# Attention loop: reciprocals eight steps behind the sums, merged small transfers, a third bias buffer, and the background fill in 112 pieces

### What does this kernel compute?

```python
scores = jnp.einsum('bhid,bhjd->bhij', q, k) * scale + gated_bias   # 16 heads of 16
attn = jax.nn.softmax(scores, axis=-1)
out = jnp.einsum('bhij,bhjd->bhid', attn, v)
...
x = _layernorm(x + attention(x))
x = _layernorm(x + experts(x))
```

### What does the change do?

The steps at which reciprocals are taken and the result is multiplied move from 29 and 35 to 33 and 40. Four transfers each of the sums and of the reciprocals become one. The product is written into `rcb` itself, so the two `ot` buffers go. The scaled bias has three buffers in place of two. The fill of `xg_d` goes out in 112 transfers of 256 rows, one every nine steps, each with a wait that ties it to the scores.

```diff
-FILL = 7
+FILL = 1
...
-FAR_AT, AV_AT, RAW_AT, INV_AT, END_AT = 6, 10, 25, 29, 35
+FAR_AT, AV_AT, RAW_AT, INV_AT, END_AT = 6, 10, 25, 33, 40
...
-    NG, NFB = 2, 3
+    NG, NFB = 3, 3
...
-        ot = [sb(f"ot{k}", [P, 512]) for k in range(2)]
...
                 sp.wait_ge(raw_done, h + 1)
-                for hh in range(4):
-                    sp.dma_start(sums[32 * hh:32 * hh + 32, :], raw[32 * hh + D:32 * hh + D + 1, :].rearrange("p (q r) -> p q r", r=NR)).then_inc(sums_in, 16)
+                sp.dma_start(sums[:], raw[D:P:32, :].rearrange("p (q r) -> p q r", r=NR)).then_inc(sums_in, 16)
...
                 if h >= 1:
-                    sp.wait_ge(ot_done, h)
-                for hh in range(4):
-                    sp.dma_start(rcb[32 * hh:32 * hh + 32, :], rc_d[h % 2, hh:hh + 1, :].to_broadcast([32, 512])).then_inc(rcb_in, 16)
+                    sp.wait_ge(ot_stored, h * 16)
+                spread = bass.AP(rc_d.tensor, h % 2 * 2048, [[512, 4], [0, 32], [1, 512]])
+                sp.dma_start(rcb[:], spread).then_inc(rcb_in, 16)
...
-                sp.dma_start(ot_d[g, b, :, s * 512:(s + 1) * 512], ot[h % 2][:]).then_inc(ot_stored[h % 2], 16)
+                sp.dma_start(ot_d[g, b, :, s * 512:(s + 1) * 512], rcb[:]).then_inc(ot_stored, 16)
...
-                if x % 64 == 40 and x < NX:
-                    row = x // 64 * (FILL * RT)
+                if x % 9 == 4 and x // 9 < SPARE // RT // FILL:
+                    sp.wait_ge(scores_done, x)
+                    row = x // 9 * (FILL * RT)
                     sp.dma_start(xg_d[row:row + FILL * RT, :].rearrange("(n p k) e -> p n (k e)", p=P, k=2),
                                  fill[:].rearrange("p (o e) -> p o e", o=1).to_broadcast([P, FILL, 2 * XW])).then_inc(filled, 16)
...
             def finish(h):
-                dve.wait_ge(rcb_in, (h + 1) * 64)
-                if h >= 2:
-                    dve.wait_ge(ot_stored[h % 2], h // 2 * 16)
-                dve.tensor_tensor(ot[h % 2][:], raw[:], rcb[:], ALU.mult).then_inc(ot_done, 1)
+                dve.wait_ge(rcb_in, (h + 1) * 16)
+                dve.tensor_tensor(rcb[:], raw[:], rcb[:], ALU.mult).then_inc(ot_done, 1)
```

More of the change, by code:

```diff
@@ L490, in attend @@
         sums_in, recip_done, rc_out, rcb_in, ot_done = (sem(n) for n in ("sums_in", "recip_done", "rc_out", "rcb_in", "ot_done"))
-        ot_stored = [sem("ot_stored0"), sem("ot_stored1")]
+        ot_stored = sem("ot_stored")
         block = es.enter_context(nc.Block())
         QK = 16 * 16
-        assert SPARE // RT // FILL == 16
+        assert SPARE // RT // FILL * 9 <= NX
         def where(x):
@@ L589, in _ @@
                     recips_in(due(x, INV_AT + 3))
-                if x % 64 == 40 and x < NX:
-                    row = x // 64 * (FILL * RT)
+                if x % 9 == 4 and x // 9 < SPARE // RT // FILL:
+                    sp.wait_ge(scores_done, x)
+                    row = x // 9 * (FILL * RT)
                     sp.dma_start(xg_d[row:row + FILL * RT, :].rearrange("(n p k) e -> p n (k e)", p=P, k=2),
                                  fill[:].rearrange("p (o e) -> p o e", o=1).to_broadcast([P, FILL, 2 * XW])).then_inc(filled, 16)
-            for k in range(2):
-                sp.wait_ge(ot_stored[k], 16 * NH // 2)
+            sp.wait_ge(ot_stored, 16 * NH)
         @block.gpsimd
@@ L764, in invert @@
             def invert(h):
-                dve.wait_ge(sums_in, (h + 1) * 64)
+                dve.wait_ge(sums_in, (h + 1) * 16)
                 if h >= 1:
```

### Where does the old version spend its time?

One profiled execution on the slowest core, in us unless ns is written; L12 is line 12 of the kernel. 1 busy time (PEld: TensorE's weight loads), 2 busy tenths in 40 slices (PEclk: granted clock), 3 DMA queues, 4 the chain that ended last, 5 costly groups with the idle time before them and its releaser, 6 DMA issues. The chain is left out here.

```text
span 4023.2 us, 65012 instructions
## 1 busy us (share of the span) xinstructions
PE 3418.4 (85%) x22516; PEld 2193.6 (55%) x22516; DVE 2160.0 (54%) x5133; ACT 2148.5 (53%) x4135; POOL 1325.9 (33%) x1787
## 2 busy tenths in 40 slices
PE   7994989898988889898889898665299999999993
PEld 4552444444444444444444444555278888888882
DVE  5676767777777777776777677345311111111115
ACT  4554877777777777786778777111032222222221
POOL 3333333333333333333333333033522222222221
PEclk9997999999999999998999999877599999999996
DMA  6665243434342433333342422643266656565666
GB/s 206 209 217 97 59 80 60 64 70 81 62 61 60 79 74 56 68 70 68 56 80 61 61 60 63 167 158 121 74 206 193 193 193 193 193 193 193 194 192 208
DMA packets 288057, 481.93 MB, mean 120 GB/s; under 512 B 66050, under 2 KB 172164, under 8 KB 269314
## 3 DMA queue, kind: packets, MB, share of 16 engines
q1 hardware_dynamic: 250114, 425.30, 40.9%
q0 software_dynamic: 26880, 35.87, 4.2%
q10 hardware_dynamic: 10752, 16.78, 1.1%
HBM read 323.47 MB, written 153.89 MB: 119 GB/s over the span
## 5 line engine op out<-in xcount | busy, mean ns | idle before, releaser
L744 DVE CUSTOM_DVE_ANT_0 tot<-sc,gbias 128x1024 f32<-128x1024 f32 x1024 | 1240.9, 1212 | 81.6 <-POOL gbias L612 61.0
L612 POOL TENSOR_SCALAR gbias<-slab_a,gs 128x484 f32<-128x484 f32 x1024 | 700.9, 686 | 1209.6 <-DVE negm L744 1153.3
L798 ACT ACTIVATE probs<-tot,negm 128x640 f32<-128x640 f32 (+2 forms) x1024 | 765.9, 748 | 366.8 <-DVE negm L744 365.9
L645 PE MATMUL sc<-ks,qs 120*128 120x512 bf16 x2048 | 633.0, 391 | 309.3 <-DVE negm L744 265.8
L1306 ACT ACTIVATE f_hid<-f_ph,f_w_up 128x256 f32<-128x256 f32 x576 | 273.3, 474 | 720.9 <-PE f_ph L1267 720.9
L807 ACT ACTIVATE far_t<-fb 128x512 f32<-128x512 f32 (+1 forms) x1024 | 579.6, 566 | 98.3 <-PE fb L682 86.6
L756 DVE COPY near_t<-pb 128x256 f32<-128x256 f32 (+1 forms) x1024 | 397.8, 388 | 233.5 <-PE pb L666 221.9
L1267 PE MATMUL f_ph<-f_xt,f_w_up 128*128 128x256 f32 x2304 | 511.1, 380 | 5.6 <-DMA f_w_up<-in_w_up 4.9
L1279 PE MATMUL f_py<-f_w_down,f_hid 128*128 128x256 f32 x2304 | 509.0, 379 | 0.0
L817 ACT ACTIVATE near_t<-pa 128x256 f32<-128x256 f32 (+1 forms) x1024 | 448.7, 438 | 94.0 <-PE pa L657 68.5
L1267 PEld LDWEIGHTS f_ph<-f_xt,f_w_up 128*128 128x128 f32 x2304 | 439.0, 191 | 66.1 <-DMA f_w_up<-in_w_up 5.3
(11 more groups left out here) (164 smaller groups left out, 2909.4 us busy)
## 6 DMA issues: line engine op xcount, KB each, us to landing
f_w_down<-in_w_down SPq DMA_DIRECT2D x72, 1152.0 KB, 5.3
f_w_up<-in_w_up SPq DMA_DIRECT2D x72, 1028.0 KB, 8.0
xg_d<-fill SPq DMA_DIRECT2D x16, 1820.0 KB, 7.2
ks<-k_d SPq DMA_DIRECT2D x192, 128.0 KB
qs<-q_d SPq DMA_DIRECT2D x192, 128.0 KB
f_xin<-xg_d SPq DMA_DIRECT2D x72, 260.0 KB, 5.2
v_d<-vt SPq DMA_DIRECT2D x16, 1024.0 KB, 6.2
vs<-v_d SPq DMA_DIRECT2D x32, 512.0 KB, 12.3
```

The lines of the kernel that those rows point to most:

```text
L612: pool.tensor_scalar(gbias[x % NG][:, SIDE:SIDE + BAND], slab[:, hh, :], gs[u % 2][:, i, hh:hh + 1], 1.0, ALU.mult, ALU.mult).then_inc(gbi ...
L645: mm = pe.matmul(sc[:, x % 2, c * 512:(c + 1) * 512], qs[u % 2][0:120, hh, i * P:(i + 1) * P], ks[u % 2][0:120, hh, c * 512:(c + 1) * 512] ...
L744: dve.tensor_tensor_reduce(tot[x % 2][:], sc[:, x % 2, :], gbias[x % NG][:, w:w + N], -1.0, 3.0e38, ALU.add, ALU.min, negm[h % 2][:, c:c + ...
L798: act.activation(probs[x % 2][:, 0:hi - lo], tot[x % 2][:, lo:hi], ACT.Exp, bias=negm[h % 2][:, c:c + 1], scale=-1.0).then_inc(near_done, 1)
```

### What were the times without the change?

| what | value |
|---|---|
| time, median of 3 | 4033.2 us (4032.66 to 4035.84) |
| the profiled execution, and its span | 4025.03 us, 4023.2 us |
| PE, DVE, ACT, POOL busy | 85%, 54%, 53%, 33% |
| the attention loop | from about 340 to 2540 us |
| a unit's loads of k and q | 12 of 128 KB |
| of the far rows of q, and the gate | 3 of 64 KB, and 16 KB |
| of v | 512 KB, 12.3 us from issue to landing |
| a background fill | 1820 KB, 16 times, 7.2 us to landing |
| sums, reciprocals to `rcb` | 256 transfers each, 2.1 and 2.0 us to landing |

### What happened to the run time?

The kernel now needs 3.2% less time.

The kernel after takes 3902.3 us (median of 8), the one before, in the same sessions, 4032.0 us: a ratio of 0.9678, with a 95% interval of 0.9666 to 0.9690. The change is worth 130 us, where 251 were forecast (4033 to 3782), and the time lies outside of the range of 3740 to 3865 us.

The account below looks back on a forecast made before the run. PE was taken as busy for 59.45 of a unit's 68.8 us, the rest one stall on the path. 4033 - 273 - 15 + 45 + 10 = 3800 us, less 20 for the clock 3780; predicted 3782, range 3740 to 3865.

Parts of the forecast that it names:

- the cause of the gain: Attention loop: the reciprocal's wait for the sums, queued behind the next unit's loads and v, nearly all goes: 273 us.
- the place of the counter-effect: At a unit's scores: PE would wait for the next unit's q, k and gate loads, 45 us in all.
- What comes back at the scores: q, k and gate loads land at 1270.1 or 1271.5, PE wants them at about 1269.9: 1 to 2 us a unit.
- The stall at the reciprocal: Reciprocal three steps after the sums waits 9.11 us; four more steps remove nearly all, 30 times: 273 us.
- The granted clock: PE, below 1 after each stall: idles less, so its clock stays up, 0.7 us a unit, 20 us gained.
- The third bias buffer: Removes VectorE's 61.0 us of waits on GpSimd; PE mostly busy then, so 15 us counted as gain.
- The small fills: Background fills of 260 KB fall ahead of the sums or v in half of the units: perhaps 10 us of waiting.
- The merged transfers: Transfers of the sums and reciprocals: claimed to be off the path, with no time counted.
- a way to the other side: Stall only moves from reciprocal to scores, fills add about 2 us to each of 30 loads: 4093 us; slower 0.03.

### Why was the prediction wrong?

It had the direction, the cause of the gain and the place of the counter-effect right, and forecast a gain of 251 us for a measured 130. The main cause of the measured outcome: the old stall, VectorE waiting for the sums, ran at the same time as a second wait, that of PE for the next unit's q, k and gate, and once the first was gone the second set the unit. In the trace of the changed kernel PE waits 107.6 us in 30 units for these loads, and with half of the q and k transfers left out, so that they land after 11.5 us and not 18.0, that wait is gone and the kernel takes 3730 us.

Term by term, the forecast's sizes against the traces:

- What comes back at the scores, forecast as 1 to 2 us a unit and 45 us in all: this is the step that failed most. It was 3.6 us a unit, 107.6 us. The forecast took the mean rate of the middle of the load, 126 GB/s, and divided 1.79 MB by it: 14.2 us, and 1.4 us for "some latency". The landing records show 17.9 us, in the kernel before as well as after, so the number could have been read.
- What the division misses is about 3.4 us that do not go with the bytes. With 768 KB fewer the loads landed 6.4 us earlier, which is 122 GB/s for the bytes left out; by an estimate from that, all 1.79 MB need 14.6 us of the 18.0. A part of the rest is the start. A transfer raises its semaphore in several increments, as its parts land; in the unit of the kernel after whose loads start at 1205.07, the first increment arrives 2.0 us after the first issue (1.7 to 2.8 us in the 30 units). Another part is that the DMA engines do not end together. In that unit packets of 512 bytes, the size of v's, move from 13.7 us on, while packets of q and k (2,048 bytes) run until 18.0 us, and v's own 16 increments come in two groups of eight.
- An estimate of that second part: if the three far transfers of 8 partitions each (192 KB) lie on 8 of the 16 engines, these carry 121 KB, not 109, and at a sixteenth of 126 GB/s need 15.7 us, which with the 2.0 us makes 17.7. The same working gives 11.5 us for the half loads, and 11.5 were measured. The Trainium skill says of the engines ("DMA: Bandwidth & Descriptors", section "Why a DMA increments its semaphore by 16 and not by 1") that the number used is the largest, up to 16, that divides the slowest dimensions. The trace agrees in count: 235 increments a unit, which is 13 x 16 for the transfers of all engines and 3 x 9 for the far ones, if each of these shows one for each of its 8 engines and one for the rest. No run changed the far transfers, and the trace does not name the engines, so that the late end comes from them is argued and not shown.
- The stall at the reciprocal, forecast as 273 us gained (30 times the 9.11 us of one unit, where the mean of VectorE's 32 waits is 8.6): VectorE's wait did fall, from 275.1 to 11.6 us. But a launch gets shorter by what PE stands idle less, and PE had work for a while after VectorE stopped: its waits for VectorE fell from 265.8 to 11.7 us, 254 us, where the stall and the bias waits together had been put at 288. The delay alone, without any other part of the change, gave 0.9669 of the time, the whole change 0.9678.
- The granted clock, forecast as 20 us gained: next to nothing was. In one stall of the kernel before, the clock fell to half at 1274.3 us with PE idle until 1278.3, so a good part of the half-clock stretch lay on idle time. Now the wait is shorter, yet the clock still falls in most units, and more of the stretch lies on work. By the clock records of the loop, 246 us were at half the clock before and PE was busy in 121 of them; after it is 184 us, and PE is busy in 130. PE's busy time stayed at 1909 us (1912 before), and it is 1854 us where the loads come early, so the clock cost some 55 us after the change. The forecast's reason holds only for waits that vanish; this one did not. The Trainium skill ("TensorE: Matmul & The Clock Gate", section "What's actually happening") has the clock at 1.2 GHz when the engine has been idle and 2.4 GHz when it has been busy; the trace agrees in the two levels, with 1.03 us for a pair of score matmuls at a granted clock of 0.50 and 0.60 us at 1.00.
- The third bias buffer, forecast as 15 us: alone it is 17 us (0.9955 of the time). On top of the delay it does not show: the delay alone does as well as the whole change, with VectorE still waiting 63.5 us for the bias. That 15 and 17 agree is luck as far as the sum goes, since the two gains do not add up.
- The small fills, forecast as a cost of 10 us: with the large fills put back the ratio was 0.9680, so neither form costs or gains anything that 0.35% can show. The merged transfers were put at nothing, and the comparison of the delay alone with the whole change shows nothing beyond its 10 us either.

The sum again with the measured terms: PE's idle time in the loop fell from 286 to 157 us, 129 us, its busy time by 3 us. The long waits make up most of it: 230.6 us in 30 units for VectorE before, 107.6 us in 30 units for the loads after, 123 us less. All of PE's waits for VectorE and for the loads together fell by 146 us; 12 of the 17 us between this and the 129 are new waits for ScalarE at the far products (14.2 us after, 2.3 before).

The forecast also named a way to the other side, that the stall only moves from the reciprocal to the scores, at 4093 us. It did move there, but less than half of it, so the kernel got faster and not slower.

The size of the delay is not what counts. With half of it (the reciprocals at step 31, the product at 37) the kernel took 0.9667 of the time, as with all four steps. In both the wait for q and k ends at a time which the loads set, and little is left of the reciprocal's own stall (30.1 and 11.6 us in all, of 275.1). The next gain is in the loads: fewer bytes, which was tried only by leaving q and k rows at the values of earlier units, or an earlier start, which is tied to the far products of the unit before and was not tried.

### What carries over to other kernels?

Before counting a stall as a gain, list everything that lands during it and ask of each who will want it and when, once the stall is gone; what comes back is the landing time less the time at which it is wanted. Take that landing time from the records of the same transfers in the trace, the last increment on the semaphore, not from bytes over a mean rate: here that was 17.9 us against 14.2 us. Price the stall itself by the idle time of the engine that bounds the loop, not by that of the engine that stalls first: in the unit looked at, 8.34 us on PE, not 9.11 on VectorE. And a wait that is merely shortened can leave the clock's cost as it was, because the half-clock stretch moves from idle time onto work.

### What did the runs show of the hardware that was not expected?

- A batch of 16 loads (1.79 MB), with the 16 DMA engines at a mean busy share of 1.07 in its middle, does not end on all of them together. In one unit after the change, packets of v, queued behind, move from 13.7 us after the first issue, while the last of q and k end at 18.0 us. v's 16 increments come in two groups of eight, 18.3 to 18.7 us and 19.1 to 20.0 us; in 22 of the 30 units the widest gap between them lies behind the eighth. Before the change v's 512 KB, issued behind the batch, are in only 1.5 us after it (19.4 against 17.9 us, means of 30).
- Waits of PE of 2.5 to 4.6 us gave no uniform clock. In 24 of 30 units the granted clock fell to half: in 16 of them before PE took up the scores, in the other 8 between 0.2 and 1.5 us after, when PE was at work again. After a wait of 3.64 us the first pair of score matmuls took 0.60 us and the next pair 1.06 us. In 6 units, with waits of 2.45 to 3.13 us, the clock stayed at full, while it fell in others with waits of 2.69 and 3.02 us. A unit at the full clock throughout took 61.5 us, one with a half-clock stretch 65.2 us, 2.7 us of it in PE's busy time: the same code has units of different lengths.
- The same matmuls (15,680 in the loop) cost 1912 us of PE time with the long stalls, 1909 us with the short ones and 1854 us with none.
